# Count-matrix tiles land in 14 pieces a row, and the matmul reads its moving operand as two pieces

### Which function is being tuned?

```python
h = gelu(x @ Wp + bp)
for W, b in ((W0, b0), (W1, b1), (W2, b2)):
    h = segment_sum((h @ W)[src] * norm[:, None], dst) + b      # layer 2
...
agg = segment_sum(edge_weight[:, None] * x[row], col)           # layer 3
h = (agg + x) @ W1.T + b1 + agg * x @ W2.T + b2
out = leaky_relu(h, 0.2)
```

### What was edited?

A row lands in 14 pieces of 224 elements (896 bytes), each followed by two unused elements, where it landed in seven parts of 448. The matmuls stay as many and as wide: each reads two neighbouring pieces as its moving operand, and its output in PSUM is written as two halves of the same 448 columns. The tiles in HBM, the ring of three buffers and all waits are as they were.

```diff
-                At = sb(c, "At", [P, NBUF, BANKS, WIDE + 2])
+                HALVES, PIECE = 2 * BANKS, WIDE // 2
+                At = sb(c, "At", [P, NBUF, HALVES, PIECE + 2])
...
-                        sp.dma_start(At[:, m % NBUF, :, 0:WIDE],
-                                     rows[r0:r0 + P, :].rearrange("r (j w) -> r j w", j=BANKS)).then_inc(s_tile[m % NBUF].h, 16)
+                        sp.dma_start(At[:, m % NBUF, :, 0:PIECE],
+                                     rows[r0:r0 + P, :].rearrange("r (j w) -> r j w", j=HALVES)).then_inc(s_tile[m % NBUF].h, 16)
...
-                                ins = nc.tensor.matmul(pS[:, j, 0:WIDE], src[:, b, :], At[:, m % NBUF, j, 0:WIDE],
+                                ins = nc.tensor.matmul(pS[:, j, 0:WIDE].rearrange("p (a w) -> p a w", a=2), src[:, b, :],
+                                                       At[:, m % NBUF, 2 * j:2 * j + 2, 0:PIECE],
                                                        start=b == 0, stop=b == NB - 1)
```

### What does the profiler show before the change?

One profiled execution on the slowest core, in us unless ns is written; L12 is line 12 of the kernel. 1 busy time (PEld: TensorE's weight loads), 2 busy tenths in 40 slices (PEclk: granted clock), 3 DMA queues, 4 the chain that ended last, 5 costly groups with the idle time before them and its releaser, 6 DMA issues. The chain is left out here.

```text
span 8814.3 us, 124153 instructions
## 1 busy us (share of the span) xinstructions
PE 6226.0 (71%) x28192; PEld 4179.5 (47%) x28192; DVE 4663.0 (53%) x12653; ACT 1363.4 (15%) x3846; POOL 5539.4 (63%) x4341
## 2 busy tenths in 40 slices
PE   3888995437778704777861399999995998555552
PEld 1777885226666603444541255555552554333331
DVE  8998897656666698788756100000002006544446
ACT  0122221024444401111122100000000003100000
POOL 0677776577777778877778756656663000577772
PEclk6555555568888855555555699999997999655555
DMA  7788884548888813444421399999995884211111
GB/s 322 258 300 299 301 297 133 157 78 233 232 229 229 231 7 50 73 73 74 68 31 1 60 306 298 298 300 300 300 299 162 305 292 172 101 52 52 52 52 34
DMA packets 1226607, 1567.45 MB, mean 178 GB/s; under 512 B 582767, under 2 KB 1067305, under 8 KB 1196555
## 3 DMA queue, kind: packets, MB, share of 16 engines
q1 hardware_dynamic: 862872, 1099.16, 38.3%
q0 software_dynamic: 338688, 205.34, 14.6%
q10 hardware_dynamic: 24816, 260.52, 7.5%
HBM read 1084.58 MB, written 479.99 MB: 178 GB/s over the span
## 5 line engine op out<-in xcount | busy, mean ns | idle before, releaser
L353 POOL DMA_INDIRECT cnt_t<-tot,idx x832 | 1539.4, 1850 | 469.9 <-issue 228.2
L353 POOL DMA_INDIRECT wgt_t<-wsum,idx x832 | 1378.2, 1657 | 698.7 <-DMA wgt_t<-wsum,idx 422.6
L349 POOL DMA_INDIRECT G<-rel_t,gi x880 | 834.0, 948 | 1113.5 <-ACT gi L1217 845.1
L353 POOL DMA_INDIRECT rec_s<-slot,pos_i x896 | 930.6, 1039 | 482.4 <-issue 432.5
L2197 PE MATMUL pS<-At,Z 128*128 128x448 f32 x2800 | 1068.7, 539 | 98.4 <-DMA At<-cnt_t 98.4
L349 POOL DMA_INDIRECT Z<-kv_t,gdst_i x880 | 843.8, 959 | 292.5 <-issue 251.3
L1239 PE MATMUL pw<-oh,G 128*128 128x128 f32 x1760 | 564.6, 468 | 548.7 <-DVE oh L1255 402.7
L2197 PEld LDWEIGHTS pS<-At,Z 128*128 128x128 f32 x2800 | 524.0, 189 | 596.2 <-issue 493.6
L1950 PE MATMUL pw<-late,Y 128*128 128x128 f32 x1760 | 694.9, 498 | 91.7 <-ACT late L1923 70.4
L1239 PEld LDWEIGHTS pw<-oh,G 128*128 128x128 f32 x1760 | 415.8, 319 | 697.4 <-issue 452.3
L2229 DVE SCALAR_TENSOR_TENSOR early<-pT,dinv,rowb 125x128 f32<-125x128 f32 x100 | 35.1, 351 | 1239.1 <-PE pT L2184 1239.1
(11 more groups left out here) (478 smaller groups left out, 10119.9 us busy)
## 6 DMA issues: line engine op xcount, KB each, us to landing
At<-cnt_t SPq DMA_DIRECT2D x300, 1568.0 KB, 8.6
wgt_t<-zt ACTq DMA_DIRECT2D x100, 1568.0 KB
At<-wgt_t SPq DMA_DIRECT2D x100, 1568.0 KB, 7.8
cnt_t<-zt ACTq DMA_DIRECT2D x60, 1568.0 KB
cnt_t<-zt SPq DMA_DIRECT2D x40, 1568.0 KB
Z<-q_t SPq DMA_DIRECT2D x880, 66.0 KB
u_d<-V SPq DMA_DIRECT2D x220, 256.0 KB
Y<-u_d SPq DMA_DIRECT2D x220, 256.0 KB
```

Of the source, the lines that this page charges most:

```text
L349: nc.gpsimd.indirect_dma_start(dst, None, table, bass.IndirectOffsetOnAxis(ap=idx.bitcast(U32), axis=0),).then_inc(s.h, 16)
L353: nc.gpsimd.indirect_dma_start(table, bass.IndirectOffsetOnAxis(ap=idx.bitcast(U32), axis=0), src, None,  **({"compute_op": ALU.add} if ad ...
```

### How fast was the old version?

| | us |
|---|---|
| median of 3 runs (8807.05 to 8833.49) | 8819.68 |
| profiled execution | 8816.07 |
| its span | 8814.3 |
| TensorE matmuls busy in the span | 6226.0 |
| VectorE, GpSimd busy in the span | 4663.0, 5539.4 |
| an `At<-cnt_t` load of 1568 KB (x300), issue to landing, median | 8.6 |
| an `At<-wgt_t` load of 1568 KB (x100), issue to landing, median | 7.8 |

### What was predicted before the run?

The prediction took the count stage to turn DMA-bound, 5.90 us a tile over TensorE's 5.37: 160 us lost, about 30 hidden, 10 off for overlapping packets, from 8820 us to 8940 us, range 8810 to 9000.

### What happened to the run time?

New time over old: 0.9957, so close to no change.

The changed kernel takes 8782.64 us (median of 7 runs, 8776.98 to 8792.43); the kernel before, run beside it, takes 8828.78. The ratio is 0.9957 with a 95% interval of 0.9947 to 0.9967: 29 to 47 us faster. The profiled execution took 8792.43 us.

What follows compares the result with a forecast made beforehand.

Steps and rivals of the forecast that it cites:

- That TensorE sets the pace in both stages: Both dense stages: TensorE is busy throughout, 5.37 us a tile in the count stage and 5.35 in the weight stage.
- That two pieces stream as one: Matmuls of both dense stages: reading two pieces instead of one part was expected to cost nothing extra.
- The price of a packet: Tile loads: 896 bytes cost 47.6 ns, on the line between 465 bytes (29.3 ns) and 1761 bytes (84.3 ns).
- adding the packet times of two queues: Count stage: 5.33 us of tile packets plus 0.57 of scatter make 5.90 a tile; 300 tiles lose 160 us.
- The prediction's own rival: Count stage: packet times hold queueing and overlap, loads land inside 10.7 us, time stays 8820 us; chance within 0.3%: 0.28.
- the scatter as fixed: Between the stages: last scatter ends at 6721.3, normalisation at 6690.9; about 30 us of the loss is hidden there.
- slack for a loss: Before the weight stage: about 30 us pass before a later count stage moves it, so 160 us lost become 130.

### Why was the prediction wrong?

**The main cause of the outcome.** The kernel is 0.4 to 0.5% faster (8828.78 to 8782.64 us, ratio 0.9957) because GpSimd's scatter into the weight matrix, which runs beside the count stage, now ends before the normalisation on VectorE, which the weight stage needs as well, and no longer holds that stage up. The gap between the two stages fell from 101.2 to 60.5 us. With seven parts as before and the last 64 scatters left out, the kernel took 8792.0 us (ratio 0.9946), with the changed layout and the same scatters left out it took 8793.1 (0.9953), and the changed kernel with all its scatters has 0.9957: taking the scatter's end out of the way gives all of the gain, and smaller pieces add nothing to it.

**That TensorE sets the pace in both stages: right.** 100 tiles take 537 us before and after, with next to no wait for a tile (2.7 us in 1500 before, 0.2 after). That two pieces stream as one was right too.

**The price of a packet: right.** It said 47.6 ns for 896 bytes; the profile has 47 ns (98.3% of 16 engines for 1500 us over 506033 packets). That it came so close is in part luck, since one end of the line was a mean over the packets of other transfers.

**The step that failed: adding the packet times of two queues and reading the sum as time an engine is taken.** The forecast put 5.33 us of tile packets and 0.57 us of scatter packets into the time of one tile, got 5.90 us, over TensorE's 5.37, and called the count stage DMA-bound, 160 us longer. The DMA share did rise to 1.08, close to that sum, and a tile still took 5.37 us. Packet times of different queues overlap; a share over 1 shows it in the profile itself, and the share of 1.00 before, beside a TensorE that hardly waited, hinted at it. The prediction's own rival, that packet times overlap and the time stays at 8820 us, was right about this stage. The loads even landed sooner, in 7.9 us instead of 8.6. The tile loads alone do bind when a row lands in 28 pieces: there a tile took about 5.75 us with the scatter and without it.

**The second step that failed: the scatter as fixed.** The prediction saw that the weight stage waited for the scatter, from 6690.9 to 6732.7 us, but used those microseconds only as slack for a loss. They were the one thing that could be gained, and the scatter's pace depends on the tile loads. In the same 1500 us, 588 scatters went out with 1792-byte tile packets and 612 with 896-byte ones: 2.55 and 2.45 us each, 66 us over the 656 scatters that run from the count stage's start on. Counted from that stage's start the last scatter began 79 us sooner; the normalisation, next in line, let only 41 of them through. With the last 64 scatters left out of both layouts, the last scatter again began 72 us sooner with 14 pieces.

**Why smaller packets help the scatter.** With a row in one run of 12544 bytes, the loads kept the engines less busy (84.2% instead of 89.6%), and yet a wait for a group of scatters rose from 5.3 to 6.6 us and the kernel took 8934.6 us (ratio 1.0111). So the scatter's pace does not follow how busy the loads keep the engines. Over the three layouts whose loads keep up with TensorE it follows the length of the tile packets: 47, 84 and 502 ns a packet, 4.6, 5.3 and 6.6 us a wait, where a wait with no loads beside it, in the gap, takes about 1.7 us. That direction fits what the Trainium skill states in "DMA: Bandwidth & Descriptors", section "Queues, rings and completion order": an engine takes its queues in turn and drains a whole packet of one before it goes to the next. Whether the page's packet is what the profile counts as one, and the turns themselves, no run here shows, and a fixed number of turns does not fit the sizes: from 47 to 84 ns the wait grew by 0.70 us, 19 packets' worth, and from 84 to 502 ns by 1.37 us, three packets' worth. With 28 pieces a row, where the loads bound, packets of 381 ns went with waits of 8.3 us, so length is not all. How the packet length slows the scatter stays open.

### What carries over to other kernels?

Before you price a change to a bulk transfer, look for what ends last at the next join, and ask whether a small transfer on the same DMA engines leads to it: its waits can change with the packet length of the bulk stream, at the same bytes. Do not add busy shares of DMA queues to find a bound; look for waits of the consumer, and for the time to landing against what the buffers allow. The piece size has two edges here: 12544 bytes slowed the scatter (ratio 1.0111), 448 bytes bound the loads (1.0268), and 896 was better than both. It was better than 1792 only because the scatter ended last: with the scatter's end out of the way the two took the same (8792.0 and 8793.1 us).

### What was not expected of the hardware?

- Pieces of 448 bytes are merged into packets and those of 896 are not: 239 packets for a load of 3584 pieces, against 506033 / 280 = 1807 for one of 1792. They also move slower: a tile in 5.75 us is 279 GB/s, with TensorE waiting. The Trainium skill, "DMA: Bandwidth & Descriptors", section "Specifications", gives 512 bytes as the least for full rate; the two sizes agree with it, though no run separates the size of a piece from the merging. With 448-byte pieces the packet times of the one queue already add up to more than the engines' time, with no scatter running (DMA view, 7000 to 7500 us):

```profile
q1 hardware_dynamic: 20879, 139.69, 101.7%
```

- Loads in twice as many packets landed sooner (7.9 us instead of 8.6, at the same pace of TensorE), and loads of whole rows in 8.1. No run here explains that.
- While VectorE combines two operands over 128x6400 elements (`TENSOR_TENSOR`), a scatter holds GpSimd about 7 us instead of 1.56; beside VectorE's reductions of the same size it does not. Timeline of the kernel before, in the gap:

```profile
6655.42 6.82 DVE L1055 TENSOR_REDUCE red<-Y 128x50 f32<-128x6400 f32 x1
6657.12 1.56 POOL L353 DMA_INDIRECT wgt_t<-wsum,idx  x1 [0.30 <-issue]
...
6662.50 6.83 DVE L1057 TENSOR_TENSOR Y<-Y,red 128x6400 f32<-128x6400 f32 x1
6662.71 8.04 POOL L353 DMA_INDIRECT wgt_t<-wsum,idx  x1 [0.30 <-issue]
```

Four of the 28 scatters in that gap took 6.6 to 8.0 us, and each of the four ended 1.4 us behind the VectorE instruction that it met (here 6670.75 against 6669.33). So the tail of the scatter cost more behind the count stage, 2.8 us a scatter, than inside it, 2.55. The Trainium skill, "GPSIMD Engine Reference", section "Specifications", says that GpSimd shares its SBUF interfaces with VectorE and contends with instructions of two SBUF inputs; these rows agree.
